# A quarter of the edges gathered by one-hot products on TensorE, and the adjacency build inside hop 0

**Trace summary.** One profiled execution on the slowest core, in us unless ns is written; L12 is line 12 of the kernel. 1 busy time (PEld: TensorE's weight loads), 2 busy tenths in 40 slices (PEclk: granted clock), 3 DMA queues, 4 the chain that ended last, 5 costly groups with the idle time before them and its releaser, 6 DMA issues.

```text
span 7748.6 us, 96638 instructions
## 1 busy us (share of the span) xinstructions
PE 4343.4 (56%) x19868; PEld 3745.0 (48%) x19869; DVE 3899.5 (50%) x8767; ACT 414.9 (5%) x1401; POOL 4100.6 (53%) x4109
## 2 busy tenths in 40 slices
PE   3543443524767777755555544555553555554799
PEld 1343443424656667744444433444443444443699
DVE  5654554578845555425555534555543555553411
ACT  0010110110000000000000000000000000000100
POOL 1466665621056666656666665666665666666000
PEclk9655555557955555555555555555555555555899
DMA  1343454413622222212222212222221222222376
GB/s 47 95 119 109 126 130 111 124 52 114 180 66 63 63 63 63 62 51 64 63 64 64 64 53 61 64 64 63 65 61 53 64 64 65 64 64 51 145 271 237
DMA packets 540070, 671.65 MB, mean 87 GB/s; under 512 B 102862, under 2 KB 425131, under 8 KB 529996
## 3 DMA queue, kind: packets, MB, share of 16 engines
q0 software_dynamic: 143584, 320.73, 15.6%
q1 hardware_dynamic: 393026, 345.94, 14.4%
q10 hardware_dynamic: 3418, 4.48, 0.2%
HBM read 511.17 MB, written 160.80 MB: 87 GB/s over the span
## 4 chain that ended last, share of the span: by engine, by line
another core or an unknown queue 28%; DVE 24%; issue 19%; PE 18%; DVEq 4%; DMA 3%; POOL 1%; SPq 1%; ACT 1%; ACTq 0%; POOLq 0%; PEldq 0%; PEld 0%
PE ps L1093 5%; DVE gap L1172 5%; DVE U L1197 5%; PE ps L868 4%; PE ps L880 3%; DVE U L1137 3%; DVE gap L1156 2%; PE ps L981 2%; DMA U<-edge_fe 2%; DVEq L1156 1%; DVE gap L1160 1%; POOL U L675 1%; DVEq L1172 1%; DVE gap L1152 1%
## 5 line engine op out<-in xcount | busy, mean ns | idle before, releaser
L675 POOL DMA_INDIRECT U<-tab_f,stage x3224 | 3187.9, 989 | 2118.9 <-issue 957.6
L880 PE MATMUL ps<-U 128*125 128x128 f32 x8160 | 2132.1, 419 | 468.9 <-DVE U L1197 277.8
L880 PEld LDWEIGHTS ps<-U 128*125 128x125 f32 x8160 | 1732.4, 301 | 679.7 <-issue 679.7
L868 PE MATMUL ps<-gap 128*128 128x125 f32 x2816 | 842.5, 453 | 1742.1 <-DVE gap L1160 985.7
L868 PEld LDWEIGHTS ps<-gap 128*128 128x128 f32 x2816 | 657.1, 324 | 1927.4 <-DVE gap L1160 1071.6
L1172 DVE SCALAR_TENSOR_TENSOR gap<-gap,U,ps 128x125 f32<-128x125 f32 x1408 | 487.8, 346 | 1863.1 <-remote 1601.7
L675 POOL DMA_INDIRECT U<-tab_he,stage x806 | 836.6, 1038 | 679.2 <-ACT stage L741 309.1
L1137 DVE TENSOR_TENSOR U<-dloc,iota_p 128x500 f32<-128x500 f32 x1225 | 835.2, 682 | 577.8 <-DMA U<-tab_f,stage 523.4
L981 PE MATMUL ps<-U 125*128 x1632 | 420.5, 439 | 677.3 <-ACT U L775 471.8
L981 PEld LDWEIGHTS ps<-U 125*128 125x128 f32 x1632 | 361.6, 326 | 736.8 <-issue 736.8
L1197 DVE TENSOR_TENSOR U<-U,ex_it 128x512 f32<-128x512 f32 x1020 | 709.1, 695 | 0.0
(11 more groups left out here) (241 smaller groups left out, 2455.3 us busy)
## 6 DMA issues: line engine op xcount, KB each, us to landing
adj<-gap SPq DMA_DIRECT2D x1408, 64.0 KB
edge_fe<-U SPq DMA_DIRECT2D x204, 256.0 KB
U<-edge_fe SPq DMA_DIRECT2D x204, 256.0 KB, 2.9
U<-tab_f,stage POOLq DMA_INDIRECT x3224
ex_it<-adj SPq DMA_DIRECT2D x30, 1600.0 KB, 6.2
U<-adj SPq DMA_DIRECT2D x30, 1600.0 KB, 6.2
fe_a<-adj SPq DMA_DIRECT2D x15, 1600.0 KB, 6.2
U<-tab_he,stage POOLq DMA_INDIRECT x806
```

The costliest lines, as they stand in the source:

```text
L675: pool.indirect_dma_start(to[:, k, j, :], None, table, bass.IndirectOffsetOnAxis(ap=stage[:, k, j:j + 1], axis=0)).then_inc(got[k], 16)
L868: mm = nc.tensor.matmul(ps[:, 7 * BANK + j * CELL:7 * BANK + (j + 1) * CELL], hot_p[:, k % 2, j, :], prod[:, k % 2, j, :], start=True, sto ...
L880: mm = nc.tensor.matmul(ps[0:BN, bass.ds(b * F, F)], hot[:, k, j, :], ga[:, k, j, :], start=False, stop=False, skip_group_check=True)
```

**Starting point.**

| | us |
|---|---|
| median of 3 runs | 7748.16 (7745.2 to 7752.09) |
| the profiled execution | 7750.38, span 7748.6 |
| TensorE, products busy | 4343.4 (56%) |
| VectorE busy | 3899.5 (50%) |
| ScalarE busy | 414.9 (5%) |
| GpSimd busy | 4100.6 (53%) |
| granted TensorE clock, mean | 0.568 of full speed |

**Computes.**

```python
# first layer: attention scores of every edge, softmax over the edges of a target node, five hops
e = leaky_relu(fh[src] * ft[dst], 0.2) ...               # 8 heads of 16
a = ex / esum[dst]                                       # share of each edge and head
f = feat0
for _ in range(5):
    msg = f[src] * a[:, :, None]                         # gather
    agg = segment_sum(msg, dst, num_segments=n)          # sum by target node
    f = 0.85 * agg + 0.15 * feat0
... layer norm, feed-forward
# second layer: h = x @ W; out = segment_sum(h[src] * norm, dst); three times
```

**Patch.** The sixteen chunks into which the items are cut are divided: twelve (612 items, 153 groups) go the old way, by indirect DMA; the edges of the other four (204 items, 26,112 edges) are ranked by cell, that is by target bucket (25) and by block of 250 source nodes (13), during the score pass. Their shares and codes are scattered by GpSimd into that order in memory, padded so that an item holds one cell only, 500 items (125 groups, "E" beside "P" for the gathered ones). In hops 1 to 4 the source rows of an E item come from the table in SBUF by two one-hot products (125 source nodes each, f32) into PSUM bank 7; SyncE broadcasts the source numbers to 125 partitions for the one-hots. ScalarE makes the E target one-hots (a Square for each item, one Relu for four).

The adjacency build leaves hops 1 to 4 for hop 0: batches of four window items, two after each group of hop 0. TensorE clears bank 7, adds the carry of the batch before by an identity product, and adds four products at the columns of their windows; ScalarE copies the bank out, and makes the row one-hots of every second batch. The sum of the edge weights moves from hop 1 into the score pass. The ring of gathered blocks grows from four groups to six.

```diff
+PC = 12
+PR = CHUNKS - PC
+PE_IN = PR * CI
+GATHER_ITEMS = PC * CI
+SUP = 2 * BN
...
+EG = 125
+KI = EG * G
...
+PGROUPS = GATHER_ITEMS // G
...
+HOP_ITERS, EPI, PPI = 12, 10, 12
+E_TAIL, P_TAIL = EG - HOP_ITERS * EPI, PGROUPS - HOP_ITERS * PPI
+UNITS, TAIL_UNITS = "EPEPEPPEPEPEPEPPEPEPEP", "EPPEPPEPPEPPEP"
+SRC_RING, P_RING = 5, 6
+P_AHEAD = 4
...
-BG = 2
-BUILD_HOPS = HOPS - 1
+BG = 4
 KW = -(-WIN_ITEM_COUNT // P)
 WIN_ITEMS = KW * P
-BUILD_ITERS = WIN_ITEMS // (BUILD_HOPS * SLOTS * BG)
+BATCHES = WIN_ITEMS // BG
+BPI = 2 * SLOTS
+BUILD_ITERS = BATCHES // BPI
...
+            pool.wait_ge(pay_built, 4)
+            for i in range(PE_IN):
+                pool.indirect_dma_start(pay_d, bass.IndirectOffsetOnAxis(ap=pay_at[:, i:i + 1], axis=0),
+                                        pays[2 * i // PE_IN][:, i % (PE_IN // 2), :], None).then_inc(pay_moved, 16)
...
+            def gather_rows(s, r, i):
+                pool.wait_ge(p_staged, r * PPI + (p_before(s) + i + 1))
+                pool.sem_inc(begun, 1)
+                k = i % P_RING
+                for j in range(G):
+                    pool.indirect_dma_start(ga_p[:, k, j, :], None, tab_f,
+                                            bass.IndirectOffsetOnAxis(ap=stage[:, k, j:j + 1], axis=0)).then_inc(got[k], 16)
...
+            def hot_dst(s, r, i):
+                act.wait_ge(e_done, r * EPI + (e_before(s) + i + 1))
+                for j in range(G):
+                    nc.scalar.activation(hot[:, 2 + i % 2, j, :], iota_bn, ACT.Square, scale=-1.0,
+                                         bias=dst_s[:, bass.ds(r * (EPI * G) + (i * G + j), 1)]).then_inc(hd_link, 1)
+                act.wait_ge(hd_link, r * (EPI * G) + G * (ODD + e_before(s) + i + 1))
+                nc.scalar.activation(hot[:, 2 + i % 2].rearrange("p g n -> p (g n)"),
+                                     hot[:, 2 + i % 2].rearrange("p g n -> p (g n)"), ACT.Relu, scale=-1.0,
+                                     bias=1.0).then_inc(hd_ready, 1)
...
+            def odd_hot(r, i):
+                act.wait_ge(batch_done, r * BPI + (i + 1))
+                for j in range(BG):
+                    nc.scalar.activation(hot_p[:, 1, j, :], iota_p[:], ACT.Square, scale=-1.0,
+                                         bias=win_p[:, bass.ds(r * (BPI * BG) + (i * BG + j), 1)]).then_inc(hd_link, 1)
+                act.wait_ge(hd_link, r * (BPI // 2 * BG) + BG * (i // 2 + 1))
+                nc.scalar.activation(hot_p[:, 1].rearrange("p g n -> p (g n)"), hot_p[:, 1].rearrange("p g n -> p (g n)"),
+                                     ACT.Relu, scale=-1.0, bias=1.0).then_inc(odd_hots, 1)
+            with act.Fori(0, BUILD_ITERS) as r:
+                for i in range(BPI):
+                    if i % 2 == 0:
+                        odd_hot(r, i + 1)
+                    act.wait_ge(batch_done, r * BPI + (i + 3))
+                    act.wait_ge(acc_out[i % 2], r * (16 * BG * BPI // 2) + 16 * BG * (i // 2 + 1))
+                    nc.scalar.copy(win_acc[:, i % 2, :, 0:CELL], ps[:, 7 * BANK:7 * BANK + BG * CELL].rearrange(
+                        "p (j n) -> p j n", n=CELL)).then_inc(acc_ready, 1)
...
+            def first_hop(r0, r1, building):
                 with pe.Fori(r0, r1) as r:
                     for k in range(SLOTS):
...
                         buckets = buckets_of(pe, item_of(r, k))
-
-                        pe.wait_ge(msgs_ready, r * (2 * SLOTS) + (msgs_before(s) + 2 * (k + 1)))
+                        pe.wait_ge(msgs_ready, r * (2 * SLOTS) + (GROUPS + 1 + 2 * (k + 1)))
                         for j, b in enumerate(buckets):
-                            if s == 1:
-                                nc.tensor.matmul(ps[0:BN, bass.ds(b + W_SUMS, 1)], hot[:, k, j, :],
-                                                 w_it[:, bass.ds(r * PER_ITER + (k * G + j), 1)],
-                                                 start=False, stop=False, skip_group_check=True)
                             mm = nc.tensor.matmul(ps[0:BN, bass.ds(b * F, F)], hot[:, k, j, :], ga[:, k, j, :],
                                                   start=False, stop=False, skip_group_check=True)
                         mm.then_inc(groups_done, 1)
+                        if building:
+                            for i in (2 * k, 2 * k + 1):
+                                window_batch(r, i)
+            def window_batch(r, i):
+                _, at = nc.values_load_multi_w_load_instructions(
+                    slot_at.bitcast(I32)[0:1, bass.ds(r * (BPI * BG) + i * BG, BG)], engines=(pe.engine,), min_val=0,
+                    max_val=(BG - 1) * CELL, skip_runtime_bounds_check_because="a window at most one on from the item before")
+                _, (carry_,) = nc.values_load_multi_w_load_instructions(
+                    carry_at[:].bitcast(I32)[0:1, bass.ds(r * BPI + i, 1)], engines=(pe.engine,), min_val=0,
+                    max_val=2 * BG * ROW, skip_runtime_bounds_check_because="a row of the two halves or the zero row")
+                pe.wait_ge(acc_ready, r * BPI + (i + 1))
+                clear((7,))
+                nc.tensor.matmul(bank(7, CELL), ident[:], carry_from[:, bass.ds(carry_, CELL)],
+                                 start=False, stop=False, skip_group_check=True)
+                pe.wait_ge(batch_ready, r * (BPI // 2 * (2 * BG + 1)) + (i + 1) * BG + i // 2 + 1)
+                if i % 2:
+                    pe.wait_ge(odd_hots, r * (BPI // 2) + (i // 2 + 1))
+                for j, to in enumerate(at):
+                    mm = nc.tensor.matmul(ps[:, bass.ds(to + 7 * BANK, CELL)], hot_p[:, i % 2, j, :], prod[:, i % 2, j, :],
+                                          start=False, stop=False, skip_group_check=True)
+                mm.then_inc(batch_done, 1)
+            def gather_group(s, r, i):
+                _, bases = nc.values_load_multi_w_load_instructions(
+                    cell_base[0:1, bass.ds(r * (EPI * G) + i * G, G)], engines=(pe.engine,), min_val=0, max_val=NB - 2,
+                    skip_runtime_bounds_check_because="the lower of two neighbouring buckets")
+                pe.wait_ge(hs_ready, r * (2 * EPI) + 2 * (e_before(s) + SRC_RING + i + 1))
+                pe.wait_ge(e_msgs, r * EPI + (e_before(s) + i + 1))
+                for j, b in enumerate(bases):
+                    for c in range(2):
+                        mm = nc.tensor.matmul(bank(7)[:, j * F:(j + 1) * F], hot_s[:, i % 2, c, j, :],
+                                              na[0:BN, bass.ds(b + c, 1), :].rearrange("p b f -> p (b f)"),
+                                              start=(c == 0), stop=(c == 1))
+                mm.then_inc(gathered, 1)
+            def sum_group(s, r, i):
+                _, buckets = nc.values_load_multi_w_load_instructions(
+                    cell_bucket[0:1, bass.ds(r * (EPI * G) + i * G, G)], engines=(pe.engine,), min_val=0, max_val=NB - 1,
+                    skip_runtime_bounds_check_because="a count of cells over the cells of a bucket")
+                pe.wait_ge(hd_ready, r * EPI + (e_before(s) + i + 1))
+                pe.wait_ge(e_msgs, r * EPI + (e_before(s) + i + 2))
+                for j, b in enumerate(buckets):
+                    mm = nc.tensor.matmul(ps[0:BN, bass.ds(b * F, F)], hot[:, 2 + i % 2, j, :], ga_e[:, i % 2, j, :],
+                                          start=False, stop=False, skip_group_check=True)
+                mm.then_inc(e_done, 1)
+            def sum_gathered(s, r, i):
+                buckets = buckets_of(pe, p_item(r, i))
+                pe.wait_ge(p_msgs, r * (2 * PPI) + 2 * (p_before(s) + i + 1))
+                for j, b in enumerate(buckets):
+                    mm = nc.tensor.matmul(ps[0:BN, bass.ds(b * F, F)], hot[:, i % 2, j, :], ga_p[:, i % P_RING, j, :],
+                                          start=False, stop=False, skip_group_check=True)
+                mm.then_inc(p_done, 1)
+            def hop_units(s, units, r):
+                seen = {"E": 0, "P": 0}
+                before = None
+                for u in units + ".":
+                    if u == "E":
+                        gather_group(s, r, seen[u])
+                    if before:
+                        (sum_group if before[0] == "E" else sum_gathered)(s, r, before[1])
+                    if u in seen:
+                        before = u, seen[u]
+                        seen[u] += 1
...
-            def build_factors(s, r, k):
-
-                i = win_item(s, r, k)
-                v.tensor_tensor(hot_p[:, k % 2], win_p[:, bass.ds(i, BG)].unsqueeze(2).to_broadcast([P, BG, P]),
-                                iota_p[:].unsqueeze(1).to_broadcast([P, BG, P]), ALU.is_equal)
-                v.tensor_tensor(hot_bk[:, k % 2], win_b[:, bass.ds(i, BG)].unsqueeze(2).to_broadcast([P, BG, NB]),
-                                iota_bn[:, 0:NB].unsqueeze(1).to_broadcast([P, BG, NB]),
```

(138 more changed lines are left out.)

582 lines of the change are left out of this document (432 added, 150 removed).

**After the run.** The kernel now needs 4.4% more time.

The changed kernel takes 8077.1 us (median of 8 runs, 8066 to 8111) against 7743.8 us before (8 runs): ratio 1.044, 95% interval 1.042 to 1.045. It is slower by 333 us. The forecast was 7180 us.

The account below looks back on a forecast made before the run. GpSimd's gathers were taken to bound hops 1 to 4, before and after. Sum: 7748 - 1650 (hops 1 to 4) + 930 (hop 0) + 150 (ranking, placing, payload, turned rows), say 7180 us, between 6780 and 7700; faster 0.87.

Parts of the forecast that it names:

- The step that GpSimd's issue bounds the old hops: Hops 1 to 4 before: 806 gathers at 989 ns plus 0.30 us issue need 1040 of 1254 us; the build adds the rest.
- The step that 612 gathers take 840 us a hop: Hops 1 to 4 after: 612 x 1.29 = 790 us, 840 with table store; GpSimd bounds, TensorE's products take 600; saves 1650.
- its reason, that hop 0 rose when nearly always busy: TensorE in the new hops: nearly always busy at half clock, a state in which hop 0's clock rose, so fast level.
- The step that hop 0 with the build takes 6 us for two batches and a group: Hop 0, about 330 us before: 176 steps of 6 us at full clock or 10 at half, 1060 or 1760 us.
- in case the clock swings: Hop 0: TensorE's clock may swing between full (1060 us) and half (1760 us), so the hop grows by about 930.
- The step that the scatter hides under hop 0: Start of hop 0: GpSimd's scatter of the payload runs hidden under the hop, with no time of its own in the sum.
- The step that ranking, placing and the payload add 150 us: Ranking and placing items, the payload's way through memory, and turned source rows between hops 0 and 1: plus 150 us by estimate.
- The stated way to the slow side: TensorE stays at 1.2 GHz: new hops 1130 us each, hop 0 1760, ending near 8830 us; slower was given 0.11.

**Why the prediction was wrong.**

The forecast was 568 us faster, and the kernel became 333 us slower. The main cause of the slowdown is the adjacency build: in its new form inside hop 0 it costs 790 us, where the old one had cost 214 us beside the gathers, net +576. The other terms, measured by runs that leave one part out: the payload scatter at the start of hop 0 costs +219, the edge-weight products in the score pass +180, rank work, payload and reloads some +40 (25 in the score pass, 15 behind the hops), and the four hops after hop 0, the build left out in both kernels, become 699 us shorter. Together this is about +316 of the 333 measured. (With the build in place the scatter costs 244 us, and the build then 25 less; the sum is the same.)

Against the forecast it is another term that counts. 1650 us were to come from hops 1 to 4 and 887 came, a miss of 763; hop 0 grew by 1013 instead of 930, a miss of 83, and all the rest by 221 instead of 150, a miss of 71.

**The step that GpSimd's issue bounds the old hops (806 gathers need 1040 us) and the build adds the rest.** This step failed. The kernel before with the build taken out still needed 1183 to 1212 us a hop. The build was worth about 54 us a hop (214 / 4), not the 214 us by which 1254 exceeds 1040. A gather took 1.47 us without the build too, and not 1.29; 0.16 us of it was GpSimd's wait in the loop between the engines: the sum on TensorE frees a block, ScalarE stages the next indices, GpSimd gathers. TensorE's hand-overs in this loop come late: in the old hops VectorE started 2.3 us after the drawn end of the build product that it waited for. The build lived in the idle time of TensorE, VectorE and SyncE, so leaving it out gave little back.

**The step that 612 gathers take 840 us a hop, and TensorE's products, 600 us at full clock, hide beside them.** This is the costliest miss: 4 x 840 = 3360 us were forecast for hops 1 to 4 and 4147 measured, 787 us more (the saving missed by a little less, since the old hops took 5035 and not 5015 us). TensorE's 2112 products did take 608 us a hop with GpSimd silent, and the clock did rise as forecast (0.99 there), though its reason, that hop 0 rose when nearly always busy, was misread: the stretch of hop 0 in which the clock rose to 0.67 was 57% busy, and an old hop at 81% busy stayed at 1.2 GHz. Two things failed. The gathers alone, with the one-hot part left out, took 896 us a hop (1.46 us each) and not 840. And the longer of the two did not set the time: with both, on the same chip, a hop took 1016 us, 120 more than the gathers alone. The 21 us from there to 1037 came with the other chip. With the same blocks of rows brought in by plain loads from SyncE a hop took 608 us. So beside GpSimd's indirect DMAs TensorE hands over late (VectorE's weighing starts 2.9 us after the drawn end of the products in the mean, in one traced place 9 us, and 0.16 us without the gathers), VectorE and ScalarE wait for it, the staging waits too, and then GpSimd itself stands idle. The granted clock of 0.80 in the hops goes with this idling: it is 0.99 with GpSimd silent.

The sign was in the profile before. In the stretch of an old hop at 81% busy TensorE never left 1.2 GHz, though in hop 0, without gathers, it was granted 0.67 in a stretch 57% busy and 1.00 soon after; and VectorE's waits in the hops were put down to "remote" for 1601.7 us, a releaser that the profile doesn't know:

```profile
L1172 DVE SCALAR_TENSOR_TENSOR gap<-gap,U,ps 128x125 f32<-128x125 f32 x1408 | 487.8, 346 | 1863.1 <-remote 1601.7 <-PE ps L868 98.8 <-issue 72.7
```

Busy time of TensorE is drawn from modelled ends, so that its products come late doesn't show in it.

**The step that hop 0 with the build takes 6 us for two batches and a group, 1060 us in all at full clock.** Right in size: without scatter and weight sums hop 0 took 1096.7 us, and behind the scatter the granted clock was 0.96. That is a growth of some 760 us. The forecast of 930 had some 200 us on top in case the clock swings; it did not, and by luck this nearly made up for the next point, so that the measured 1013 us look close.

**The step that the scatter hides under hop 0.** Wrong: 204 scatters of nine words a row cost 244 us (1341.0 against 1096.7). During the 265 us of the scatter GpSimd is busy, DMA moves 9 to 14 GB/s in four full stretches of 50 us, and TensorE gets 10 to 22 matmul instructions done in each; seven build batches in a row were followed by their readers only 18 to 50 us after their drawn end, and 0.2 us in the mean once the scatter was over. The stall shows in the timeline of the changed kernel as two engines that start at once with no known releaser:

```profile
2038.81 1.91 PE L1108 MATMUL ps<-gap 128*128 128x125 f32 x8
...
2083.41 0.58 ACT L1028 COPY gap<-ps 128x500 f32<-128x500 f32 x1 [43.95 <-remote]
2083.45 0.69 DVE L1480 TENSOR_TENSOR gap<-U,iota_p 128x512 f32<-128x512 f32 x1 [43.94 <-remote]
```

**The step that ranking, placing and the payload add 150 us.** The score pass grew by 205 us and the part behind the hops by 15. That the size came near is luck: 180 us are the edge-weight products, to which the forecast gave no term, and some 40 us are left for what it named. The 816 products have one column each, but each takes two loads of weights of 326 ns and two matmul instructions of 299 ns at 1.2 GHz (means), in a pass in which VectorE and ScalarE wait for TensorE. In their old place, hop 1, they had cost some 27 us (1212 against 1184, without the build).

**The stated way to the slow side**, TensorE staying at 1.2 GHz, did not happen: the clock was 0.80 in the hops and 0.96 in hop 0 behind the scatter. The time ended on that side without it.

**What to carry to other kernels.**

Before work is moved off a path, take it out alone and time the rest: here the build cost 214 us beside the gathers and, in its new form, 790 us in a phase in which TensorE was busy for 39.6 and VectorE for 44.4 of 50 us. How much of the difference is the place and how much the form, no run tells. Work moved from GpSimd's gathers to TensorE is not hidden behind them while GpSimd keeps issuing; measure the two together (here 608 and 896 us apart, 1016 together on the same chip), or bring the rows by another engine's DMAs where their addresses allow it. When pace is forecast from an instruction's duration and issue, measure the stage's own pace too: 1.29 us a gather by the rows, 1.46 to 1.47 in the hops. Where a profile says "remote" or a consumer starts long after its producer's drawn end, look at the semaphore records and at the starts of the waiting engines before trusting TensorE's busy share.

**What the runs showed of the hardware.**

Beside GpSimd's back-to-back indirect DMAs, what waits for TensorE starts late. With 612 gathers a hop, VectorE's weighing began 2.9 us in the mean after the drawn end of the products that it waits for, and 0.16 us with the gathers left out, or with the same number and size of blocks loaded by SyncE at 95 GB/s; TensorE itself followed VectorE after 0.12 to 0.13 us in the mean in all these runs. Whether the product or only its signal is late, the traces don't tell. It does not go by traffic: the delay was worst (seven times 18 to 50 us) at 9 to 14 GB/s, during the scatters, and nil (0.01 us) in the convolutions at some 270 GB/s. SyncE is slow there too: its register operations took some 37 ns each in the middle of hop 0, and 700 ns each between two stores during the scatters. VectorE and ScalarE instructions that had started kept their durations (693 and 580 ns). By the Trainium skill (SBUF — State Buffer, Who interferes with whom) TensorE's ports in SBUF are shared with no other engine and only VectorE and GpSimd share a pair. By that rule TensorE would have been on time beside the gathers; the measurement differs, by some 2.7 us a hand-over, and it decides. That it is a port that they share is not shown: which part of the chip it is, no run here tells, and it stays open.
